# A row load moved behind the weight loads, and three smaller reorderings, in a two-layer graph network kernel

### What is the reference?

```python
def gat_layer(x, W, a_s, a_d, b, edge_index, concat):
    h = (x @ W).reshape(n, H, C)
    alpha_s = jnp.einsum('nhc,hc->nh', h, a_s)
    alpha_d = jnp.einsum('nhc,hc->nh', h, a_d)
    e = jax.nn.leaky_relu(alpha_s[src] + alpha_d[dst], NEG_SLOPE)
    m = jax.ops.segment_max(e, dst, num_segments=n)
    e = jnp.exp(e - m[dst])
    denom = jax.ops.segment_sum(e, dst, num_segments=n)
    alpha = e / (denom[dst] + EPS)
    out = jax.ops.segment_sum(h[src] * alpha[:, :, None], dst, num_segments=n)
    return (out.reshape(n, H * C) if concat else out.mean(axis=1)) + b

h = jnp.maximum(_layernorm(x), 0.0)
h = gat_layer(h, W1, a_s1, a_d1, b1, edge_index, concat=True)     # 8 heads
x = x + gat_layer(jax.nn.elu(h), W2, a_s2, a_d2, b2, edge_index, concat=True)
# then a layer norm, a relu and one graph convolution with W and b, added to x
```

### What does the change do?

- `spread` keeps the store of the columns where it was; the wait for that store and the load of the rows become `spread_back`, which SyncE does at the last step of the pass. For pass 1's early spread both stay together.
- The high half of the weights' sum is made at the start of step `sum_at` on ScalarE, ahead of `h_biased`; the low half is made on VectorE in the same step, ahead of `h_elu` and `h_low` (in the first pass one step later).
- ScalarE takes no W2 square ahead of the third group's high digits; all 24 follow the logit rows. The W2 pairs take four places in turn from the start, so that two, not six, are loaded before the last W1 sums are done.
- The averages 2 to 6 of the layer norm are made together at chunk 28, and not one each at the chunks 27 to 31; ScalarE does three of the relu steps of x, which need them, ahead of the first group's high digits.

```diff
-        W2_PLACE = [n % 2 if n < 6 else (n - 4) % 4 for n in range(4 * KT)]
+        W2_PLACE = [n % 4 for n in range(4 * KT)]
...
             sp.dma_start(ab_dram[par].rearrange("a (t p) -> p a t", p=P), ab[par][:],
                          allow_slow_non_contiguous=True).then_inc(m_abs, 16)
+
+        def spread_back(sp, v, par):
+
             sp.wait_ge(m_abs, v * 16 + (16 + S))
             sp.sem_inc(m_sp, 1)
             sp.dma_start(ab_rows[par][:], ab_dram[par].partition_broadcast(P)).then_inc(m_abr[par], 16)
...
                     spread(sp, 2, 0)
+                    spread_back(sp, 2, 0)
...
                     if t == spread_at:
                         spread(sp, reg(sp, u + 2), j)
+                    if spread_at is not None and t == last:
+                        spread_back(sp, reg(sp, u + 2), j)
...
-            for n in range(6):
+            for n in range(2):
                 stage_w2(sp, n)
             sp.wait_ge(s_v, 2 * KT * H)
-            for n in range(6, 8):
+            for n in range(2, 4):
                 stage_w2(sp, n)
...
-            for n in range(8, 4 * KT):
+            for n in range(4, 4 * KT):
                 stage_w2(sp, n)
...
-                    elif j >= 27:
-                        averages(dve, j - 25)
+                    elif j == 28:
+                        for n in range(2, 7):
+                            averages(dve, n)
...
+                    if t == (sum_at + 1 if first else sum_at):
+                        sum_low(dve, at, j + 1, par)
                     if s is not None and not first:
                         exponent_terms(dve, at, j + 1, s, par, hv)
...
-                    if t == sum_at + 1:
-                        sum_low(dve, at, j + 1, par)
...
-            for b in range(NT):
-                high_digit(act, 0, b)
-            squares_w1(act, 5)
             act.wait_ge(s_stat, 7)
             for n in range(NT + 1):
+                if n == 3:
+                    for b in range(NT):
+                        high_digit(act, 0, b)
+                    squares_w1(act, 5)
...
-            for n in range(4):
-                squares_w2(act, n)
             for b in range(NT):
                 high_digit(act, 2, b)
...
-            for n in range(4, 4 * KT):
+            for n in range(4 * KT):
                 squares_w2(act, n)
...
+                    if t == sum_at:
+                        sum_high(act, at, j + 1, par)
                     if 0 <= i < KT:
                         h_biased(act, at, j, i)
...
-                    if t == sum_at:
-                        sum_high(act, at, j + 1, par)
```

### What does the profiler show before the change?

How to read it: one execution, slowest core, us unless ns; L and a number is a source line. 1 busy time by engine, 2 the same in 40 slices (tenths; PEclk the granted TensorE clock), 3 DMA queues, 4 the chain that set the end, 5 groups by cost and what they waited for, 6 DMA issues and landing times.

```text
span 1818.6 us, 25140 instructions
## 1 busy us (share of the span) xinstructions
PE 1730.8 (95%) x8766; PEld 903.5 (50%) x8766; DVE 1397.6 (77%) x2457; ACT 874.7 (48%) x1288; POOL 2.4 (0%) x12
## 2 busy tenths in 40 slices
PE   7999899989989999999999999999999999999999
PEld 3444344434444444444444444444444445469659
DVE  8989579868878887877878787877878768678821
ACT  5799565735253444444353534444353534458220
POOL 0000000000000000000000000000000000000000
PEclk9999999999999999999999999999999999999999
DMA  7444651332222414132233414132332314311001
GB/s 254 143 134 137 246 197 52 128 90 70 82 82 79 129 33 133 45 108 64 87 82 105 119 50 134 31 120 63 88 81 69 90 48 149 111 32 38 9 28 70
DMA packets 135625, 173.27 MB, mean 95 GB/s; under 512 B 21912, under 2 KB 98248, under 8 KB 133200
## 3 DMA queue, kind: packets, MB, share of 16 engines
q1 hardware_dynamic: 133376, 165.43, 29.9%
q10 hardware_dynamic: 2128, 6.29, 0.9%
HBM read 164.78 MB, written 6.91 MB: 94 GB/s over the span
## 4 chain that ended last, share of the span: by engine, by line
PE 56%; DVE 14%; DMA 12%; ACT 9%; issue 7%; SPq 1%; DVEq 0%; ACTq 0%
PE ps L1950 24%; PE ps L1839 8%; DMA ab_dram<-ab 7%; PE ps L1970 7%; PE ps L1983 6%; DMA w_raw<-in_L_gnn_W_dram 4%; PE ps L2123 3%; PE ps L2131 3%; DVE w_low L926 3%; ACT h_high L1579 2%; PE ps L1895 2%; DVE w_low L921 2%; ACT w_high L1559 1%; ACT dst_hot L1398 1%; DVE tb L877 1%
## 5 line engine op out<-in xcount | busy, mean ns | idle before, releaser
L1950 PE MATMUL ps<-p_high,xh 128*128 128x512 f16 x720 | 274.1, 381 | 2.4 <-DVE work L913 2.3
L1950 PE MATMUL ps<-p_low,xh 128*128 128x512 f16 x720 | 273.9, 380 | 0.0
L1950 PE MATMUL ps<-p_high,xl 128*128 128x512 f16 x720 | 273.7, 380 | 0.0
L1970 PE MATMUL ps<-z_high,w_high 128*128 128x512 f16 x576 | 219.8, 382 | 28.2 <-DVE w_low L921 26.7
L1839 PE MATMUL ps<-dst_hot,src_hot 128*128 128x512 f16 x1024 | 225.6, 383 | 15.4 <-DVE dst_hot L753 6.2
L1970 PE MATMUL ps<-z_low,w_high 128*128 128x512 f16 x576 | 219.6, 381 | 0.0
L1970 PE MATMUL ps<-z_high,w_low 128*128 128x512 f16 x576 | 219.4, 381 | 0.0
L1549 ACT ACTIVATE z_high<-work 128x512 f16<-128x512 f32 x96 | 60.7, 632 | 241.7 <-DVE work L913 241.7
L1839 PEld LDWEIGHTS ps<-dst_hot,src_hot 128*128 128x128 f16 x1024 | 100.3, 99 | 140.3 <-issue 11.0
L1536 ACT ACTIVATE p_high<-tb 128x512 f16<-128x512 f32 x126 | 79.6, 631 | 146.7 <-DVE tb L877 146.7
L1983 PE MATMUL ps<-w_high,h_high 128*128 128x512 f16 x760 | 139.0, 326 | 9.6 <-DVE w_low L926 9.5
(11 more groups left out here) (266 smaller groups left out, 2901.4 us busy)
## 6 DMA issues: line engine op xcount, KB each, us to landing
w_raw<-in_L_gnn_W_dram SPq DMA_DIRECT2D x192, 384.0 KB, 3.7
wv<-in_L_gnn_W_dram SPq DMA_DIRECT2D x48, 384.0 KB, 3.8
mask_half<-mask_dram SPq DMA_DIRECT2D x14, 1024.0 KB, 7.5
work<-in_L_gnn_W_dram SPq DMA_DIRECT2D x14, 768.0 KB, 6.2
as_row<-logit_rows SPq DMA_DIRECT2D x16, 512.0 KB, 5.3
wv<-in_L_gnn_W_dram SPq DMA_DIRECT2D x10, 768.0 KB, 6.2
ab_rows<-ab_dram SPq DMA_DIRECT2D x15, 512.0 KB, 5.1
arow<-in_L_gnn_a_src_dram SPq DMA_DIRECT2D x8, 384.0 KB, 5.5
```

What stands on the lines that cost most here:

```text
L1950: mm = pe.matmul(bank[(k + 1) % 2], a[:, s, kk], b[j][:, s, :], start=(s == 0 and n == 0), stop=(s == NT - 1 and n == 2))
L1970: mm = pe.matmul(bank[(i + 1) % 2], a[:, i % 2, k, :], b[:, k, :], start=(k == 0 and n == 0), stop=(k == KT - 1 and n == 2))
```

### How long did it take before?

| what | value |
|---|---|
| median of 3 runs | 1821.43 us (1819.81 to 1824.13) |
| the profiled execution's own time | 1820.61 us |
| its span in the profile | 1818.6 us |
| granted TensorE clock, mean | 0.992 |
| TensorE busy (matmuls) | 1730.8 us, 95% |
| VectorE busy | 1397.6 us, 77% |
| ScalarE busy | 874.7 us, 48% |
| `ab_dram<-ab` on the chain that ended last | 7% of the span |
| `w_raw` loads on that chain | 4% of the span |
| W2 pairs for the squares (`work<-in_L_gnn_W_dram`) | 14 of 768 KB, 6.2 us to landing |
| `ab_rows<-ab_dram` | 15 of 512 KB, 5.1 us to landing |

### What was predicted before the run?

The prediction took TensorE, busy for 1730.8 of 1818.6 us, to bound the kernel. Gains of 36 (passes), 1.5 (second pass), 4 (W2 squares) and 1 us (averages, relu) made 42.5 us, so 1779 us, range 1768 to 1796.

### What happened to the run time?

Run time went down by 2.7%.

The changed kernel takes 1772.32 us (median of 4 runs, 1768.78 to 1776.25) against 1822.37 us before: a ratio of 0.9727, 95% interval 0.9700 to 0.9754, or 50 us less. On another chip, where the kernel before took 1806.10 us, the same changed kernel took 1763.55 us, a ratio of 0.9764 (0.9744 to 0.9784), 42.6 us less.

The account below looks back on a forecast made before the run.

Parts of the forecast that it names:

- The change takes SyncE's wait out from between the loads: In each pass: without SyncE's 10.6 us wait, the W1 load lands several microseconds sooner, more than the 2 us missing.
- the load might queue behind the store: In each pass: even if the W1 load must queue behind the store, it lands several microseconds sooner than before.
- 12 passes at 3.0 us, 36 us: In the usual passes: 3.0 us won in each of 12, of TensorE's 3.2 us idle per pass; 36 us together.
- At most its idle 87.8 us can be won: Whole kernel: TensorE is busy for 1730.8 of 1818.6 us, so only its idle 87.8 us can be won.
- VectorE should keep pace: In a usual pass: VectorE is busy for 65.6 of 82 us, so it should not fall behind.
- the rows are first read over 10 us later: At the pass's end: rows go out, land in 5.1 us and are first read after two z tiles, over 10 us later.
- The way to the other side: Late rows delay VectorE's weights; 12 passes lose 2 us each, giving 1845 us; slower by over 0.2% had chance 0.03.
- The sum's earlier low half keeps the pass's opening free: At each pass's opening: the weights' sum, its low half made earlier, no longer delays TensorE; no size of its own.
- 1.5 us for the second pass: In the second pass, counted apart from the 12 usual passes: 1.5 us won.
- 4 us: Counting stage, third group's end: without W2 squares ahead of the digits, 4 of TensorE's 5.8 us idle come back.
- about 1 us: Counting stage: the moved averages and relu steps together win about 1 us.
- The sum, 42.5 us: Whole kernel: the terms 36 + 1.5 + 4 + 1 us added up to the total forecast gain.

### Why was the prediction right on the time, and where its reasons missed?

The prediction was 1779 us, in a range of 1768 to 1796; measured were 1772.32 us, or 50 us less than before where 42.5 were forecast.

**The main cause of the outcome.** The 512 KB load of the two spread rows no longer stands in front of the late W1 load. With the wait and that load both put back beside the store the kernel took 1790.50 us; with the wait alone put back, on the same chip, 1767.57 us: 22.9 us hang on the row load. The W1 load left 10 us behind the store in both, and its tile was used 6.2 us later with the row load in front, 3.9 us later without it (medians of 12 passes). In one usual pass the sixth W1 tile lands 17.4 us behind the store's issue in the kernel before and is in use 14.4 us behind it in the changed one; these 3 us cover the 2 us that TensorE stood waiting in each of 12 passes, and VectorE and ScalarE no longer carry a delay into the next pass. That pass went from 82.0 to 78.4 us, and all passes from the second to the last one's opening from 1152.9 to 1112.0 us, in the two traces of the first chip.

**"The change takes SyncE's wait out from between the loads": the step that missed.** The prediction named SyncE's 10.6 us in the wait as what made the load late, and the row load only as something that goes out later. On one chip the changed kernel took 1763.55 us and, with the wait back in its old place, 1765.87 us: the wait itself is worth 2.3 us. A load issued 3.5 us behind the store was used at 668.33 us, one issued after the store had landed at 668.43 us. The prediction's clause that the load might queue behind the store described what happens; it did not draw the consequence, that the wait then costs almost nothing, and that the gain comes from the 512 KB that used to go first.

The Trainium skill, "DMA: Bandwidth & Descriptors", section "Queues, rings and completion order", says that each DMA engine consumes its descriptors in ring order, and that all of SyncE's copies use one row of rings. The rates in the traces agree: with the store in flight and the load behind it under way, all transfers together move at 7 to 31 GB/s but for two slices at 99 and 70, and the rate climbs to 289 to 381 GB/s once the store has landed. They do not show by themselves that the order in the rings is the reason.

**"12 passes at 3.0 us, 36 us": right for a pass on the first chip, too much on another.** From the store in the first usual pass to that in the twelfth, 11 passes, it took 902.5 us before (509.8 to 1412.3) and 868.2 us now (498.7 to 1366.9), 3.1 us less per pass; all passes together gave 40.9 us there. On the chip where the changed kernel took 1763.55 us, the kernel before with the sum's new place alone took 1799.23 us, and the changed one was 22.3 us shorter in the passes; with the 6.9 us that the sum's place had brought by then, the passes gave about 29 us there, an estimate that puts all of the 6.9 us in the passes. Why the kernel before loses more in its passes on the first chip is open.

**"At most its idle 87.8 us can be won": not a bound.** TensorE's busy time was taken as fixed, but for the same 8766 products it fell from 1730.8 to 1715.6 us, 15.2 of the span's 51.7 us; the idle time gave the other 36.5, of which its waits for W1's low half, W2's low half and the sum's low half gave 33.2 (49.9 to 16.7 us). In the passes busy time fell from 1109.9 to 1099.6 us. Part of that is the granted clock: the kernel before has two stretches of passes in which it falls to the lower level, 1.2 GHz (mean 0.57 from 1025 to 1029 us and 0.58 from 1435 to 1439 us), where 14 products start 0.43 instead of 0.215 us apart, about 3 us in all; each follows a wait of TensorE, 2.7 and 2.2 us long. The changed kernel has no such stretch in these passes, only one of 0.53 from 364.9 to 368.0 us, at the second pass's opening, where the kernel before has one too (0.50 from 374.4 to 378.0 us). Where the rest lies is open. Runs differ in the clock: the changed kernel's other runs have a mean of 0.994 instead of 0.998 and took 1770.28 to 1776.25 us.

**"VectorE should keep pace", "the rows are first read over 10 us later": both held.** The pass of 78.4 us has VectorE busy for 64.9 us and TensorE for all of it. The rows' load leaves at 690.49 us and they are first read at 700.50. No wait for the late rows appears on VectorE beyond one of 6.9 us, where the kernel before has one of 6.4 us. The way to the other side, rows that come too late, did not happen.

**"The sum's earlier low half keeps the pass's opening free", and 1.5 us for the second pass.** With the W1 load still late the sum's new place alone took the kernel from 1806.10 to 1799.23 us, 6.9 us. Once the load is early it is worth about 2 us: with the sum at its old place the changed kernel took 1769.44 us, and with the sum at its new place and SyncE's wait back 1767.57 us on the same chip, a difference inside the runs' scatter (1768.74 to 1773.21 and 1763.50 to 1770.65). The two parts mend the same delay, so their gains overlap. The second pass's opening wait stayed at 5.6 us: that term was nil.

**The counting stage, "4 us" for the W2 squares and "about 1 us" for the averages: mis-sized, 5 us where 12.0 were measured.** The kernel before with the split of store and row load alone took 1781.39 us; with both reorderings of the counting stage added it took 1769.44 us on the same chip. In the first chip's traces the product that makes the logits, at the end of the third group of edge chunks, came 9.7 us earlier. Without the change to the W2 squares it came 6.3 us later again, at 194.39 us: the prediction had read 5.8 us of idle time from one 20 us window and taken 4 of them. The averages were the larger miss. Put back, the third group starts 4.4 us later. The kernel before has ScalarE idle for 7.63 us ahead of the first digits and then late with its one-hots, for which TensorE waits 2.4 us; after that wait its granted clock falls to the lower level (0.50 from 121 to 124 us) and the next 29 products take 7.95 us, 0.274 us each, where the 87 ahead of the wait took 18.95 us, 0.218 each. The three relu steps fill ScalarE's idle time, and wait and slow stretch are both gone. A wait's cost is thus more than its length: 2.4 us and another 29 x 0.056 = 1.6 us. TensorE's rows of the kernel before:

```profile
99.70 18.95 PE L1839 MATMUL ps<-dst_hot,src_hot 128*128 128x512 f16 x87
121.08 7.95 PE L1839 MATMUL ps<-dst_hot,src_hot 128*128 128x512 f16 x29 [2.44 <-ACT dst_hot L1398]
```

**The sum, 42.5 us: partly luck.** On the first chip both its terms were too small, for the passes (37.5 us, 40.9 measured) and for the counting stage (5 us, 9.5 measured up to the passes' opening). On another they missed in opposite directions, and the sum came out almost exactly. There the whole change brought 42.6 us (1806.10 to 1763.55 us): the sum's new place alone brought 6.9 us, and the rest 35.7 us, of which 12.8 lie in the counting stage and 22.3 in the passes. So about 29 us came in the passes where 37.5 were forecast, and 12.8 in the counting stage where 5 were. The gains of single parts may not be added: the split of store and row load brought 26.4 us in the kernel before (1807.77 to 1781.39 us), with the sum still at its old place, and part of that is the same delay that the sum's 6.9 us relieve. The 50 us of the first comparison belong to a chip on which the kernel before was slower (1822.37 us); no trace of the kernel before exists from the faster chips.

### What carries over to other kernels?

When a queue's engine waits for a small store and then issues loads, ask what the loads would do without the wait: if they queue behind the store's transfers anyway, removing the wait buys little (2.3 us here), and the order of the big loads behind it decides (22.9 us). Put a load that is needed only in the next pass behind those needed now. And when two parts of a change relieve the same late chain, size them together, since the second finds little left to relieve. Do not take an engine's busy time for a floor when its clock can differ from run to run and from stretch to stretch.

### What did the runs show of the hardware that was not expected?

- A store of 4 KB in single 4-byte elements takes 10.5 us to land (8.9 to 11.4; the median was 9.0 to 11.5 in the other runs), almost three times a 384 KB weight load's 3.7 us (median from 620 to 720 us), and what is issued behind it is late: a W1 load 3.5 us behind it was used 10.2 us after its issue, one issued after it 3.7 us after. The Trainium skill, "DMA: Bandwidth & Descriptors", section "Rules for kernel authors", says that a strided last dimension becomes one descriptor per element; the window from the store's issue until the tile's use agrees, with 1080 packets under 512 B for the store's 1024 elements.
- The kernel before differs more between chips than the changed one: on the two chips where both ran, 1822.37 and 1806.10 us (16.3 us apart) against 1772.32 and 1763.55 us (8.8 us apart). On two more it took 1807.77 and 1816.66 us.
- The granted clock can fall to its lower level behind waits of TensorE of two to three microseconds (0.50 from 121 to 124 us, after a wait of 2.4 us), so a short wait can cost more than it lasts. It does not always: in the passes of the kernel before, a wait of 2.4 us at 531.7 us was followed by no such stretch, and one of 2.2 us at 1434.9 us was.
